# A feature-interaction tower: products made on transposed slots, nine tables looked up by matmul, a plain fp32 second layer

## The chip, the cores and the metric

One core of one Trainium2 chip runs the program. The metric is the device time of one execution in microseconds (us).

## The reference, cut to what matters

```python
e = jnp.stack([tbl_0[ids[:, 0]], ..., tbl_15[ids[:, 15]]], axis=1)      # (2048, 16, 16)
A  = jnp.repeat(r_x0, 16, axis=1)                                       # x: (2048, 39, 16)
Bm = jnp.repeat(e, 39, axis=2).reshape(2048, 16 * 39, 16)
z  = jnp.einsum('bnh,bnd,nk,khd,kd->bkh', A, Bm, alpha, w, hv[..., 0])  # (2048, 16, 16)
h = jnp.concatenate([z.reshape(2048, 256), dense_ctx], axis=1)          # (2048, 272)
h = jnp.maximum(h @ W_top1 + b_top1, 0.0)                               # 272 -> 512
h = jnp.maximum(h @ W_top2 + b_top2, 0.0)                               # 512 -> 256
y = h @ W_top3                                                          # 256 -> 1
```

Sixteen tables of 1000 to 125000 rows of 16 floats are looked up for 2048 batch rows. Every field f of x meets a window of at most 8 neighbouring embedding values ("places"), because the repeat of e over 39 fields is a regular stretch of its 256 values. So for each batch row and head h the products x[f, h] * e[m] are formed for the (f, m) pairs that occur, and they are contracted with a matrix made from alpha, w and hv. Three dense layers follow. All is fp32 in and out.

## The kernel before

The batch is worked in 8 tiles of 256 rows (`NT`, `TB`), each as two halves of 128 rows on the partitions (`BT`).

**Set-up.** Five small tables (`SMALL`) are looked up by matmul. There are 10 rounds, one for each table and half of the batch. In a round TensorE spreads the ids over the partitions (`spread_ids`, L821), ScalarE copies them (`copy_spread`, L652), DVE compares them with row numbers to get one-hots of 125x1024 (`one_hots`, L470; 5 for a table of 1250 rows, 4 for one of 1000, in a ring of 12 buffers), TensorE multiplies the one-hots with three bf16 parts of the table (`look_up`, L838, two parts of 512 columns), ScalarE copies (L664), TensorE turns the result back (L857) and DVE merges it into `emb` (`keep_looked`, L479 and L484). Between rounds the weights are prepared: `cut_alpha`, `split_dense`, `sum_alpha` (L880), `turn_alpha` (L891), `turn_dense` (L916), `make_m` (L900, L903).

**Gathers.** The other 11 tables are gathered by GpSimd from the start: for each tile, 22 indirect DMAs (11 tables, two halves) of 128 rows of 64 bytes (L422). The tile's DVE work waits for them on `gathered`.

**A tile.** x arrives as 128 batch rows with 39 x 16 floats (`x_in`, two buffers). DVE copies the embedding windows into slots (L547, 17 copies) and multiplies them with x, batch on the partitions (L563, ten products of up to 1024 columns; both inputs are in SBUF). The contraction needs the (field, place) pairs on the partitions, so TensorE turns each product (`turn`, L938, 80 transposes of 128x128 a tile), ScalarE copies the PSUM to SBUF (`copy_products`, L747, ten of 128x1024), and TensorE contracts it (`contract`, L953, ten groups of four matmuls side by side in column groups of 32). The order in the tile is `turn` two steps ahead of `contract`, with the MLP's pieces of earlier tiles placed among the steps by the table `MLP_AT`.

**MLP.** Both first layers use a high and a low part of weights and activations in fp32r, three matmuls for each product: the first in `mlp` L977 and L981, the second in L990 (24 matmuls a tile). ScalarE writes h1 and its high part (L764), DVE the low part (`h1_low`, L530). The third layer is plain fp32 (L1001). The last tile's MLP has an order of its own (`last_mlp`, L1011, L1023, L1041).

Queues: the loads go out on SP (16 of them for the first layer's weights), half of the small tables' loads on ScalarE's queue. The tiles 2 to 5 run in a hardware loop on each engine, the others are written out.

Of the kernel before, what the change touches and what calls it, by code (L numbers as in the profile page):

```python
# [14 lines left out]
P = 128  # L39
# [27 lines left out]

MLP_AT = {0: [("L2 1", 2)], 2: [("L3", 2)], 3: [("L1 0", 1)], 4: [("L1 1", 1)], 5: [("L1 2", 1)], 6: [("L1 3", 1)],
          9: [("L2 0", 1)]}
MLP = ["L1 0", "L1 1", "L1 2", "L1 3", "L2 0", "L2 1", "L3"]  # L70

MLP_AT_LAST = {0: [("L2 1", 2)], 2: [("L3", 2)], 3: [(what, 1) for what in MLP[:4]], 5: [("L2 0", 1), ("L2 1", 1)],
               7: [("L3", 1)]}
LAG = 2

SMALL = [13, 14, 9, 1, 15]
GATHERED = [i for i in range(TABLES) if i not in SMALL]

GATHERS = [[i for i in GATHERED if i <= 6], [i for i in GATHERED if 6 < i <= 13], [i for i in GATHERED if i > 13]]
# [16 lines left out]
NHOT = 12  # L96
# [5 lines left out]
CUT_STEP = HALVES_STEP + 4  # L102
DENSE_STEP = CUT_STEP + 2 * PARTS - 1 + 2
W1D_STEP = DENSE_STEP + 2 * PARTS - 1
WEIGHTS_STEP = W1D_STEP + 2
N_SMALL_LOADS = 5
N_WEIGHT_LOADS = 2 * HALF + 4
# [5 lines left out]
def first_embedding(f):  # L113

    first, count, m, step = next(r for r in RUNS if r[0] <= f < r[0] + r[1])
    return m + step * (f - first)


def feature_runs():


    def fits(f, m):
        return 256 * f // F >= m >= 0 and (256 * f + 255) // F < m + R <= EMB
    runs, f = [], 0
    while f < F:
        end = min(F, FC * (f // FC + 1))
        best = (f, 0, 0, 0)
        for step in range(R):
            for m in range(256 * f // F, max(0, 256 * f // F - 2) - 1, -1):
                n = 0  # L130
                while f + n < end and fits(f + n, m + step * n):
                    n += 1
                if n > best[1]:
                    best = (f, n, m, step)
        runs.append(best)
        f += best[1]
    return runs


RUNS = feature_runs()  # L140


def constants():
# [8 lines left out]
    for n in range(16 * F):  # L152
        g, row, f = n // P, n % P, n // 16
        low, high = 16 * n // F, (16 * n + 15) // F
        for d in range(D):
            (below if (16 * n + d) // F == low else above)[row, g, d] = 1.0
        for side, m in enumerate((low, high)):
            slot[row, g, side, R * (f % 8) + m - first_embedding(f)] = 1.0
# [7 lines left out]
    for i in range(2):  # L166
        for part in range(PARTS):
# [3 lines left out]
            "ident": ident, "below": below, "above": above, "slot": slot, "block": block}  # L171


def interaction_tower(nc, dense_ctx, ids, tables, x0, w_top1, b_top1, w_top2, b_top2, w_top3,
                      w, alpha, hv, consts, const_at, out):
    G = FP // 8
    NALPHA = 16 * F
    with ExitStack() as ctx:  # L178
# [10 lines left out]
        assert [table.shape[0] for table in tables] == TABLE_ROWS  # L189
# [17 lines left out]
        half_rows = const_view("half_rows")  # L207
        ident_b = sb("ident_b", [P, P], BF16)
# [5 lines left out]
        w2_hi = sb("w2_hi", [P, N1 // P, N2], F32R)  # L214
        w2_lo = sb("w2_lo", [P, N1 // P, N2], F32R)

        w1d_in = sb("w1d_in", [P, D * N1 // P])
        w1d_part = sb("w1d_part", [P, PARTS, D * N1 // P], BF16)
        w1d_six = sb("w1d_six", [len(W_PARTS) * D, N1], BF16)
        w3_in = sb("w3_in", [P, N2 // P])  # L220
        w3 = sb("w3", [P, N2 // P, 32])
        b1 = sb("b1", [P, N1 // P])
        b2 = sb("b2", [P, N2 // P])
        hv_col = sb("hv_col", [P, 2])
# [910 lines left out]
```

## Time and profile before

| | |
|---|---|
| median of 3 runs | 289.74 us (289.46 to 289.91) |
| span of the profiled execution | 288.3 us |
| busy: TensorE, weight loads, DVE, ScalarE, GpSimd | 233.2, 166.5, 169.7, 150.3, 204.2 us |
| moved by DMA | 9.23 MB, mean 32 GB/s |
| mean granted clock of TensorE | 0.926 of full speed |

The profiled execution is known by its span, from its first instruction to its last; the runs' times hold what lies around a span as well, so that the span stands 1.4 us below their median. Busy time counts an engine's instructions alone; how much of it matters is told by the chain of work that ended last and by the waits. A granted clock of 1.00 is 2.4 GHz.

### The profile page before, as it was taken

Reading aid. Unit: us, or ns where it says so; the run is one execution under the profiler, and the core shown is the slowest. Engines: PE = TensorE matmul, PEld = TensorE weight load, DVE = VectorE, ACT = ScalarE, POOL = GpSimd, SP = SyncE. Lnnn points to the kernel's source line nnn. Section 1 sums busy time; section 2 is a strip of 40 time slices with the busy share of each in tenths; the row PEclk is TensorE's granted clock in tenths of the full one; section 3 lists DMA queues with packets and bytes.
Section 4 is the critical chain, followed back from the end, with each engine's and each line's share of the span. In section 5 each row is a group of like instructions: output and inputs, shape, how many; then the busy total and the mean of one; then the engine's idle time right before and its main releaser. Section 6 shows DMA issues by size and latency. Waiting matters only on the chain.

```text
span 288.3 us, 5607 instructions
## 1 busy us (share of the span) xinstructions
PE 233.2 (81%) x2140; PEld 166.5 (58%) x2140; DVE 169.7 (59%) x352; ACT 150.3 (52%) x246; POOL 204.2 (71%) x180
## 2 busy tenths in 40 slices
PE   0689789999999939984797829783899749795994
PEld 0546456766677727763565627562677437575774
DVE  3699998999956365452828074443818092625423
ACT  2547366767768514842284506742375416555272
POOL 3777777787878787787878777777878777772000
PEclk9999889999999986999599969999599969999798
DMA  5575300000430003000310003000300100000000
GB/s 102 52 153 122 95 8 8 5 7 7 106 100 6 7 6 97 8 7 6 71 32 5 6 5 95 6 5 7 93 7 6 9 5 9 6 7 4 0 2 1
DMA packets 22521, 9.23 MB, mean 32 GB/s; under 512 B 16742, under 2 KB 20070, under 8 KB 22502
## 3 DMA queue, kind: packets, MB, share of 16 engines
q1 hardware_dynamic: 13809, 7.32, 10.0%
q0 software_dynamic: 5632, 1.45, 6.5%
q10 hardware_dynamic: 3061, 0.20, 0.7%
q8 instruction: 13, 0.21, 0.3%
q14 instruction: 6, 0.05, 0.0%
HBM read 8.85 MB, written 0.01 MB: 31 GB/s over the span
## 4 chain that ended last, share of the span: by engine, by line
POOL 70%; issue 19%; PE 6%; DMA 2%; DVE 1%; POOLq 0%; ACT 0%
POOL emb L422 70%; PE turned L938 2%; PE z_banks L953 1%; DMA ids_all<-in_ids 1%; PE shared L990 1%; PE turned L1023 1%; PE shared L1041 1%; DMA emb<-in_tbl,ids_all 1%; DVE prod_ab L563 1%; POOLq L178 0%; PE shared L1001 0%; DVE emb_slot L547 0%; PE turned L1011 0%; DVE h L635 0%; ACT y L774 0%
## 5 line engine op out<-in xcount | busy, mean ns | idle before, releaser
L422 POOL DMA_INDIRECT emb<-in_tbl,ids_all x176 | 204.0, 1159 | 57.0 <-issue 53.3
L747 ACT ACTIVATE prod_t<-turned 128x1024 f32<-128x1024 f32 x80 | 82.5, 1031 | 84.4 <-PE turned L938 83.7
L938 PE MATMUL turned<-const,prod_ab 128*128 128x128 f32 x512 | 75.0, 293 | 38.1 <-DVE prod_ab L563 38.0
L938 PEld LDWEIGHTS turned<-const,prod_ab 128*128 128x128 f32 x512 | 61.9, 151 | 49.2 <-issue 36.9
L563 DVE TENSOR_TENSOR prod_ab<-x_in,emb_slot 128x1024 f32<-128x1024 f32 x64 | 74.2, 1220 | 1.3
L547 DVE COPY emb_slot<-emb 128x32 f32 (+3 forms) x136 | 17.5, 198 | 59.0 <-DMA emb<-in_tbl,ids_all 59.0
L953 PE MATMUL z_banks<-prod_t,m_ab 128*32 128x256 f32 x512 | 43.4, 414 | 0.0
L530 DVE TENSOR_TENSOR h_lo<-h,h_hi 128x512 fp32r<-128x512 f32 x16 | 11.1, 696 | 34.3 <-ACT h_hi L764 34.2
L838 PE MATMUL z_banks<-prod_ab,small_parts 125*96 125x512 bf16 x96 | 28.0, 420 | 2.3 <-DVE prod_ab L470 2.3
L470 DVE TENSOR_SCALAR prod_ab<-prod_t,const 125x1024 bf16<-125x1024 f16 x48 | 20.4, 492 | 2.1 <-ACT prod_t L652 2.0
L764 ACT ACTIVATE h<-shared,b 128x256 f32<-128x256 f32 x28 | 13.3, 475 | 12.1 <-PE shared L981 12.0
L664 ACT ACTIVATE prod_t<-z_banks 96x512 bf16<-96x512 f32 x20 | 11.8, 592 | 13.7 <-PE z_banks L838 13.5
L838 PEld LDWEIGHTS z_banks<-prod_ab,small_parts 125*96 125x96 bf16 x96 | 11.8, 134 | 12.0 <-issue 4.4
L938 PE MATMUL turned<-const,prod_c 128*128 128x128 f32 x128 | 17.4, 278 | 0.0
L563 DVE TENSOR_TENSOR prod_c<-x_in,emb_slot 128x896 f32<-128x896 f32 x16 | 16.8, 1089 | 0.9 <-DVE emb_slot L547 0.2
L938 PEld LDWEIGHTS turned<-const,prod_c 128*128 128x128 f32 x128 | 13.8, 140 | 5.9 <-issue 2.9
L953 PEld LDWEIGHTS z_banks<-prod_t,m_ab 128*32 128x32 f32 x512 | 10.4, 111 | 11.7 <-issue 10.3
L821 PE MATMUL turned<-ident_h,ids_h 128*128 128x128 f16 x80 | 8.0, 265 | 9.8 <-DVE ids_h L457 8.3
L981 PE MATMUL shared<-z_hi,w1z_hi 128*128 128x256 f32 x56 | 14.8, 348 | 0.0
L821 PEld LDWEIGHTS turned<-ident_h,ids_h 128*128 128x128 f16 x80 | 6.8, 122 | 11.9 <-DVE ids_h L457 8.3
L764 ACT ACTIVATE h_hi<-shared,b 128x256 fp32r<-128x256 f32 x28 | 13.3, 475 | 0.0
L981 PE MATMUL shared<-z_lo,w1z_hi 128*128 128x256 f32 x56 | 12.1, 300 | 0.0
(105 smaller groups left out, 235.8 us busy)
## 6 DMA issues: line engine op xcount, KB each, us to landing
x_in<-in_r_x SPq DMA_DIRECT2D x8, 624.0 KB
emb<-in_tbl,ids_all POOLq DMA_INDIRECT x176
prod_ab<-in_W_top SPq DMA_DIRECT2D x16, 32.0 KB
prod_ab<-in_W_top SPq DMA_DIRECT2D x1, 512.0 KB
const<-in_consts SPq DMA_DIRECT2D x1, 496.5 KB, 4.8
small<-in_tbl ACTq DMA_DIRECT2D x4, 39.1 KB
small<-in_tbl SPq DMA_DIRECT2D x4, 39.1 KB
ids_all<-in_ids SPq DMA_DIRECT2D x1, 128.0 KB, 3.1
```

What stands on the lines that cost most here:

```text
L422: pool.indirect_dma_start(emb[:, c, D * s:D * (s + 1)], None, tables[s], bass.IndirectOffsetOnAxis(ids_all[:, c, s:s + 1], 0)).then_inc(ga ...
L470: nc.vector.tensor_scalar(hot[0:ROWS, n % NHOT], ids_b[0:ROWS, r % NIDS], row_of[chunks][0:ROWS, chunk:chunk + 1], None, ALU.is_equal).the ...
L547: nc.vector.tensor_copy(emb_slot[:, p, :, R * f:R * (f + n)].rearrange("p c (f r) -> p c f r", r=R), windows(embeddings, m, n, stride)).th ...
L563: nc.vector.tensor_tensor(to.rearrange("p h (f r) -> p h f r", r=R), rows.unsqueeze(3).broadcast_to([P, n, count, R]), slots.unsqueeze(1). ...
L664: nc.scalar.activation(looked_t[0:n, r % 2, 512 * part:512 * (part + 1)], z_ps[part][0:n], ACT.Copy).then_inc(looked_copied, 1)
L747: nc.scalar.activation(prod_t[:, (STEPS * p + s) % NPROD], turned[s % 2][:], ACT.Copy).then_inc(copied, 1)
L764: last = nc.scalar.activation(to[:, m + i], source[:, i], ACT.Relu, bias=b1[:, m + i:m + i + 1])
L821: last = mm(flat(turned[r % 2])[:, P * c:P * (c + 1)], ids_h[:, HB // P * half + c, i:i + 1].broadcast_to([P, P]), ident_h[:], start=True, ...
L838: last = mm(z_ps[part][0:2 * PARTS * D, :], small_parts[:, at:at + 2].rearrange("p i j d -> p (i j d)"), hot[0:ROWS, n % NHOT, 512 * part: ...
L938: last = nc.tensor.transpose(turned[s % 2][:, q, P * c:P * (c + 1)], slots, ident)
L953: last = mm(z_ps[zt][32 * q:32 * (q + 1), 0:TB], weights, prod_t[:, (STEPS * p + s) % NPROD, q], start=s < 2, stop=s == LAST_OF[zt], tile_ ...
L981: last = mm(to, weights[:, zt, cols], z[:, p, zt], start=False, stop=n == 2 and zt == 1)
```

## The change

- **Layout.** x comes already laid out by (h parity, field) rows of 8 heads x 256 batch rows; one load of 1 MB copies each row of 8 KB to four (or, for the last eight fields, eight) partitions. A tile has five slots A0, A1, B0, B1, C0: 128 partitions of (h parity, field, 4 places; 8 places for C0) by 2048 columns. A ring of 9 such buffers holds x, and 4 more hold products.
- **Embedding.** For each tile TensorE turns the embeddings (`turn_e`, four transposes), ScalarE keeps a high part and DVE a low part (fp32r), and TensorE spreads them to the slots' partitions in two passes with a 0/1 matrix `sel` (`spread_e`, 12 matmuls). The result stays in PSUM.
- **Products.** DVE multiplies x in SBUF by the slot in PSUM, five instructions of 2048 columns; A1, B1 and C0 are written over their x. They are contracted as they are: no transposes, no copies by ScalarE, no slot copies.
- **Look-ups.** Nine tables are looked up by matmul, in 18 rounds, with a ring of 8 one-hots; GpSimd gathers seven tables, 14 indirect DMAs a tile.
- **Loads.** ids, small tables, weights and vectors come one array each, laid out by partition; the constants grow by `sel`.
- **Second layer.** Plain fp32, 8 matmuls a tile in place of 24; `h1_hi`, `h1_low` and their copies go.
- The hardware loop is gone; all 8 tiles are written out.

```diff
-SMALL = [13, 14, 9, 1, 15]
+SMALL = [13, 14, 9, 1, 15, 3, 6, 7, 11]
+FIRST_SPLIT, SECOND_SPLIT = 1, 5
-NHOT = 12
+NHOT = 8
...
         @block.sync
+            def load(g):
+                t, i = divmod(g, XS)
+                if g >= XRING:
+                    sp.wait_ge(slot_used, SLOTS * (t - XRING // XS) + (A1, B1, C0)[i] + 1)
+                rows = slice(XROWS * i, min(XROWS * (i + 1), FP * 2))
+                n = rows.stop - rows.start
+                sp.dma_start(ring[:, g % XRING], x_slots[t, rows].unsqueeze(1).broadcast_to([n, P // n, SLOT_N])).then_inc(
+                    x_loaded[g % XRING], 16)
...
+            for g in range(5):
+                load(g)
+            sp.dma_start(w1z.rearrange("p z n -> p (z n)"), weights_in[:, 0:2 * N1]).then_inc(weights_loaded, 16)
+            sp.dma_start(flat(w2), weights_in[:, 2 * N1:]).then_inc(w2_loaded, 16)
+            sp.wait_ge(split, REST_STEP)
+            load(5)
+            load(6)
             sp.wait_ge(split, W1D_STEP)
             for i, part in enumerate(W_PARTS):
                 sp.dma_start(w1d_six[D * i:D * (i + 1)], w1d_part[:, part]).then_inc(w1d_loaded, 16)
+            sp.wait_ge(alpha_turned, 1)
+            load(7)
+            load(8)
+            for g in range(XRING, XS * NT):
+                load(g)
...
         @block.vector
+            def e_low(t):
+                dve.wait_ge(e_copied, t + 1)
+                nc.vector.tensor_tensor(emb_lo[:], emb_turned, emb_hi[:].bitcast(F32), ALU.subtract).then_inc(e_split, 1)
+            def product(t, s):
+                g = XS * t + s // 2
+                if s in (A0, B0, C0):
+                    dve.wait_ge(x_loaded[g % XRING], 16 * (g // XRING + 1))
+                    dve.wait_ge(e_ready, XS * t + s // 2 + 1)
+                if s in (A0, B0) and t >= PRODS // 2:
+                    dve.wait_ge(slot_used, SLOTS * (t - PRODS // 2) + s + 1)
+                x = ring[:, g % XRING].rearrange("p (h n) -> p h n", h=HALF)
+                nc.vector.tensor_tensor(product_of(t, s), x, emb_slots[s].unsqueeze(1).broadcast_to([P, HALF, TB]),
+                                        ALU.mult).then_inc(prod_ready, 1)
+            def tile(t):
+                product(t, A0)
+                product(t, A1)
+                if t + 1 < NT:
+                    e_low(t + 1)
+                if t == 0:
+                    split_weights()
+                else:
+                    z_low(t - 1)
+                product(t, B0)
+                product(t, B1)
+                product(t, C0)
...
         @block.tensor
+            def turn_e(t):
+                k, p = divmod(t, 2)
+                if t:
+                    pe.wait_ge(e_split, t)
+                for mc in range(2):
+                    pe.wait_ge(gathered[p][mc], 16 * len(GATHERS[mc]) * BT * (k + 1))
+                    for c in range(BT):
+                        last = nc.tensor.transpose(emb_turned[:, mc, P * c:P * (c + 1)],
+                                                   emb[:, BT * t + c, P * mc:P * (mc + 1)], ident)
+                last.then_inc(e_turned, 1)
+            def spread_e(t, i):
+                pe.wait_ge(e_split, t + 1)
+                if t:
+                    pe.wait_ge(prod_ready, SLOTS * (t - 1) + (A1, B1, C0)[i] + 1)
+                if i < 2:
+                    for s in (2 * i, 2 * i + 1):
+                        mm(emb_slots[s], sel[:, s], emb_hi[:, i], start=True, stop=False)
+                        last = mm(emb_slots[s], sel[:, s], emb_lo[:, i], start=False, stop=True)
...
+            def contract(t, s):
+                pe.wait_ge(prod_ready, SLOTS * t + s + 1)
+                x = product_of(t, s)
+                for i in range(2):
...
+                    for q in range(QUADS):
+                        n = QUADS * i + q
+                        last = mm(z_ps[i][32 * q:32 * (q + 1), 0:TB], m_all[:, s, n], x[:, n],
+                                  start=s == A0, stop=s == C0, tile_position=(0, 32 * q))
...
-                    for n, (weights, h) in enumerate([(w2_hi, h1_hi), (w2_lo, h1_hi), (w2_hi, h1_lo)]):
-                        for i in range(N1 // P):
-                            last = mm(shared[0][:, m], weights[:, i, cols], h[:, i],
-                                      start=n == 0 and i == 0, stop=n == 2 and i == N1 // P - 1)
+                    for i in range(N1 // P):
+                        last = mm(shared[0][:, m], w2[:, i, cols], h1[:, i], start=i == 0, stop=i == N1 // P - 1)
...
+            def tile(t):
+                if t >= 2:
+                    mlp("L2 0", t - 2, t % 2)
+                contract(t, A0)
+                if t + 1 < NT:
+                    turn_e(t + 1)
+                if t >= 2:
+                    mlp("L2 1", t - 2, t % 2)
+                contract(t, A1)
+                if t >= 2:
+                    mlp("L3", t - 2, t % 2)
+                if t >= 1:
+                    mlp("L1 0", t - 1, (t - 1) % 2)
+                    mlp("L1 1", t - 1, (t - 1) % 2)
+                contract(t, B0)
+                if t >= 1:
+                    mlp("L1 2", t - 1, (t - 1) % 2)
+                    mlp("L1 3", t - 1, (t - 1) % 2)
+                contract(t, B1)
+                if t + 1 < NT:
+                    spread_e(t + 1, 0)
+                    spread_e(t + 1, 1)
+                else:
+                    mlp("L2 0", t - 1, (t - 1) % 2)
+                    mlp("L2 1", t - 1, (t - 1) % 2)
+                contract(t, C0)
+                if t + 1 < NT:
+                    spread_e(t + 1, 2)
```

## Rows read from the trace of the kernel before

**Rows 1.** The page: busy time of each engine, and the chain that ended last.

```profile
PE 233.2 (81%) x2140; PEld 166.5 (58%) x2140; DVE 169.7 (59%) x352; ACT 150.3 (52%) x246; POOL 204.2 (71%) x180
...
POOL 70%; issue 19%; PE 6%; DMA 2%; DVE 1%; POOLq 0%; ACT 0%
```

**Rows 2.** Groups by line and form: count | busy us, mean ns | idle before.

```profile
L422 POOL DMA_INDIRECT emb<-in_tbl,ids_all x176 | 204.0, 1159 | 57.0 <-issue 53.3 <-DMA ids_all<-in_ids 3.7
L747 ACT ACTIVATE prod_t<-turned 128x1024 f32<-128x1024 f32 x80 | 82.5, 1031 | 84.4 <-PE turned L938 83.7
L938 PE MATMUL turned<-const,prod_ab 128*128 128x128 f32 x512 | 75.0, 293 | 38.1 <-DVE prod_ab L563 38.0
```

**Rows 3.** Waits: who waited for whom, us in total, times, longest.

```profile
DVE emb_slot L547 <- DMA emb<-in_tbl,ids_all: 59.0, 11, 8.6
```

**Rows 4.** The chain that ended last, its end: start us, us, what.

```profile
260.54 2.47 DMA emb<-in_tbl,ids_all
...
280.15 1.38 PE turned L1023 x12
281.53 2.73 PE shared L1041 x24
```

**Rows 5.** Timeline of POOL: start us, us, engine, line, operation, idle before.

```profile
17.47 0.99 POOL L422 DMA_INDIRECT emb<-in_tbl,ids_all  x1 [0.30 <-issue]
...
49.32 1.16 POOL L422 DMA_INDIRECT emb<-in_tbl,ids_all  x1 [0.30 <-issue]
...
55.94 0.94 POOL L422 DMA_INDIRECT emb<-in_tbl,ids_all  x1 [0.30 <-issue]
...
104.52 1.91 POOL L422 DMA_INDIRECT emb<-in_tbl,ids_all  x1 [0.30 <-issue]
...
115.39 0.94 POOL L422 DMA_INDIRECT emb<-in_tbl,ids_all  x1 [0.30 <-issue]
```

**Rows 6.** Timeline of DVE, in the set-up and in two tiles.

```profile
22.45 2.06 DVE L470 TENSOR_SCALAR prod_ab<-prod_t,const 125x1024 bf16<-125x1024 f16 x5
...
55.87 0.42 DVE L479 TENSOR_TENSOR prod_ab<-shared,in_half 128x256 f32<-128x256 f32 x1
...
71.69 1.23 DVE L515 TENSOR_TENSOR w1z_lo<-prod_ab,w1z_hi 128x1024 fp32r<-128x1024 f32 x1
...
74.21 0.69 DVE L523 TENSOR_TENSOR z_lo<-z_sb,z_hi 128x512 fp32r<-128x512 f32 x1
...
104.40 4.63 DVE L563 TENSOR_TENSOR prod_ab<-x_in,emb_slot 128x1024 f32<-128x1024 f32 x4
```

**Rows 7.** Timeline of TensorE: three rounds, fp32 at 128 columns, contractions.

```profile
22.35 1.03 PE L838 MATMUL z_banks<-prod_ab,small_parts 125*96 125x512 bf16 x4
...
24.75 1.24 PE L838 MATMUL z_banks<-prod_ab,small_parts 125*96 125x512 bf16 x5
...
27.58 1.24 PE L838 MATMUL z_banks<-prod_ab,small_parts 125*96 125x512 bf16 x5
...
50.39 0.66 PE L900 MATMUL turned<-whv_diag,alpha_slot 128*128 128x128 f32 x4
50.99 0.44 PE L903 MATMUL turned<-whv_diag,alpha_slot 128*64 128x128 f32 x4
...
54.79 1.04 PE L938 MATMUL turned<-const,prod_c 128*128 128x128 f32 x8
...
277.03 1.14 PE L953 MATMUL z_banks<-prod_t,m_ab 128*32 128x256 f32 x16
```

**Rows 8.** Windows: length, busy time of each engine, TensorE's clock, DMA share, GB/s.

```profile
78.00:79.00 1.00, 1.00 (x16) 0.73 (x14) 1.00 (x2) 0.43 (x2) 1.00 (x1) 1.00 1.02 407
27.00:32.00 5.00, 3.58 (x36) 2.30 (x34) 4.83 (x9) 3.60 (x5) 4.09 (x4) 1.00 0.83 221
...
200.00:210.00 10.00, 6.86 (x44) 5.15 (x45) 8.17 (x14) 3.27 (x6) 8.17 (x7) 0.66 0.25 69
...
240.00:250.00 10.00, 10.00 (x98) 7.09 (x95) 2.96 (x10) 8.11 (x15) 7.56 (x9) 1.00 0.08 7
```

More of the change, by code:

```diff
@@ L113, in first_embedding @@
 def first_embedding(f):
[L115 to L140, printed above, removed]
+    return min(256 * f // F, EMB - R)
 def constants():
@@ L170, in constants, with interaction_tower @@
     return {"rows4": rows[4], "rows5": rows[5], "half_rows": half_rows, "combine": combine,
-            "ident": ident, "below": below, "above": above, "slot": slot, "block": block}
-def interaction_tower(nc, dense_ctx, ids, tables, x0, w_top1, b_top1, w_top2, b_top2, w_top3,
-                      w, alpha, hv, consts, const_at, out):
+            "ident": ident, "below": below, "above": above, "slot": slot, "block": block, "sel": sel}
+def interaction_tower(nc, ids, tables, small_tables, x_slots, weights_in, vectors_in, consts, const_at, out):
     G = FP // 8
-    NALPHA = 16 * F
     with ExitStack() as ctx:
@@ L276, in interaction_tower, with words @@
-        w2 = words(1, 1, 2048 + 2 * N1, N1 // P * N2).rearrange("p (m n) -> p m n", n=N2)
+        emb_hi = sb("emb_hi", [P, 2, TB], F32R)
+        emb_lo = sb("emb_lo", [P, 2, TB], F32R)
+        ring = sb("ring", [P, XRING + PRODS, SLOT_N])
+        def words(slot, at, n):
+            return ring[:].rearrange("p s n -> p (s n)")[:, SLOT_N * slot + at:SLOT_N * slot + at + n]
+        split_chunks = [2 * sum(CHUNKS_OF[i] for i in part)
+                        for part in (SMALL[:FIRST_SPLIT], SMALL[FIRST_SPLIT:SECOND_SPLIT], SMALL[SECOND_SPLIT:])]
@@ L605, in _ @@
                     split_dense()
-            dve.wait_ge(looked_ready, len(SMALL))
-            products(0, 0, False)
-            dve.wait_ge(hot_used, HOTS_BEFORE[-1])
-            dve.wait_ge(looked_ready, NR)
-            products(0, 1, False)
-            with dve.Fori(1, NT // 2 - 1) as k:
-                products(k, 0, True)
-                products(k, 1, True)
-            products(NT // 2 - 1, 0, True)
-            products(NT // 2 - 1, 1, True, last=True)
+            keep_looked(NR - 2)
+            keep_looked(NR - 1)
+            e_low(0)
+            for t in range(NT):
+                tile(t)
             t, p = NT - 1, 1
@@ L1101, in _ @@
-            tile(NT // 2 - 1, 1, 2, False, MLP_AT_LAST)
-            last_mlp()
-_INS = ["dense_ctx", "ids"] + [f"tbl_{i}" for i in range(TABLES)] + [
-    "r_x0", "W_top1", "b_top1", "W_top2", "b_top2", "W_top3", "L0_rec_w", "L0_rec_alpha", "L0_rec_hv"]
+            pe.wait_ge(looked_ready, NR)
+            turn_e(0)
+            for i in range(XS):
+                spread_e(0, i)
+            pe.wait_ge(setup_act, 6)
+            for t in range(NT):
+                tile(t)
+            mlp("L3", NT - 2, (NT - 2) % 2)
@@ new lines, in _, with x_slots, small_chunks @@
+            last_mlp()
+def x_slots(x0):
+    x = np.asarray(x0).reshape(NT, TB, F, H // 2, 2).transpose(0, 4, 2, 3, 1)
+    rows = []
+    for f0, n in FIELDS:
+        part = np.zeros((NT, 2, n, H // 2, TB), np.float32)
+        part[:, :, 0:min(n, F - f0)] = x[:, :, f0:min(f0 + n, F)]
+        rows.append(part.reshape(NT, 2 * n, SLOT_N))
+    return np.concatenate(rows, axis=1)
+def small_chunks(tables):
+    parts = np.zeros((P, sum(2 * CHUNKS_OF[i] for i in SMALL), D), np.float32)
+    at = 0
+    for i in SMALL:
+        n = CHUNKS_OF[i]
+        parts[0:ROWS, at:at + 2 * n] = np.asarray(tables[i]).reshape(2, ROWS, n, D).transpose(1, 2, 0, 3).reshape(ROWS, 2 * n, D)
+        at += 2 * n
+    return parts.reshape(P, -1)
```

545 lines of the change are left out of this document (218 added, 327 removed).

## The prediction

> **What bounds the kernel now.** I read the page first. GpSimd (POOL) is busy 71% of the span, TensorE more, but the chain that ended last is 70% POOL at L422 and 19% "issue" [rows 1]; the reader is to see that the chain is the queue of gathers, not the busiest engine. By line, L422 is 176 indirect DMAs of 1.159 us [rows 2] with about 0.3 us between them [rows 5], so 1.46 a piece and about 257 us, from 4.2 to 261.5. DVE lost 59.0 us waiting for them [rows 3], tile after tile. The last gather is issued at 260.54 and lands 2.47 us later [rows 4]; what follows is the last tile and the last MLP. So the time is gathers, plus a tail of about 25 us. Inside a tile TensorE turns the products (512 transposes for two of the three chunks) and ScalarE copies them back (80 copies of 1.03 us) [rows 2]; both are long, but hidden under the gathers from about 100 us on.
>
> A gather does not always take the same. With DVE idle it takes 0.94, so 1.24 with its issue (at 115.39) [rows 5]. Beside the products of L563 it takes 1.91 (at 104.52, beside the four from 104.40) [rows 5, 6]: it starts 0.12 into a 1.16 us product and ends 0.87 after the next begins, as if it stood still until the product it met was over. Beside the one-hots of the set-up the pitch from 17.47 to 49.32 is 31.85/22 = 1.45 [rows 5].
>
> **The change, part by part.**
> *Gathers.* Nine tables are looked up by matmul, not five, so 7 x 16 = 112 gathers remain. The set-up keeps DVE in one-hots to about 81 us (below), at pitch 1.45: ten gathers by 17.47 and 44 more by 81. The other 58 run beside the new products. These read x from SBUF and the embedding from PSUM. The nearest row: the gather at 55.94 starts under a DVE multiply of L479 that reads PSUM and SBUF (55.87 to 56.29) and still takes 0.94 [rows 5, 6]. So I take 1.24 each: 58 x 1.24 = 72, done by 153, landed by 156. The bound from above is a gather that waits out each product, one for each 2.2 us (a rival, below).
> The Trainium skill, "SBUF — State Buffer", section "Who interferes with whom", says the same of ports: a DVE instruction with one SBUF input, outside the two-port modes, does not contend with GpSimd; one with two does with a GpSimd instruction that reads SBUF. This trace agrees (0.94 beside L479, 1.91 beside L563). By that rule the sum is the one below; without it, that of rival C.
>
> *Set-up.* Before, rounds 1 to 9 end and the first tile's transposes begin at 54.79 [rows 7]. A round with five chunks takes 27.58 - 24.75 = 2.83 on TensorE, one with four 24.75 - 22.35 = 2.40 [rows 7]; DVE's five one-hots take 2.06 [rows 6] with two merges behind them, a little less than TensorE. Eight rounds come in: 1250-row tables give five chunks, 1000-row ones four, so two of five and six of four: 5.7 + 14.4 = 20.1. Splitting the second group of tables adds some 3 us of DVE, of which I let 1 through (the ring of one-hots, now 8, holds 1.6 rounds of lead); make_m's halves add 1. So 76.9. DVE's other edits here (fewer memsets, a bigger constant load of 0.9 MB, one load where there were many) I cost at nothing: the first round waits for the ids' spread and ScalarE's copy, and ScalarE loses its queue of table loads. If that cover is gone, the 0.4 MB more of constants costs 1 us at 407 GB/s [rows 8].
> Then a serial hand-over: last merge, four transposes, ScalarE's high part, DVE's low part, the first spread. At 0.7 for each pass over 512 columns (the 0.69 at 74.21) [rows 6], 0.13 a transpose (1.04 for 8) and 0.115 for a two-pass matmul of 256 columns (1.38 for 12) [rows 4, 7], with hand-overs, 4.4. Products start at 81.3.
>
> *A tile on DVE.* A product of 1024 columns repeats every 1.14 (4.63 for four, the last one's end included) [rows 6]; 2048 columns at the same slope, 2.21. Five are 11.05. The low parts of z and of the embedding add 0.65 each. Sum 12.4; the 17 slot copies go.
> *A tile on TensorE.* Gone: 80 transposes of 0.13, 10.4 us. A contraction is as before, 0.57 for eight instructions (1.14 for 16) [rows 7]: ten are 5.7. Spreads: 12 x 0.115 = 1.4; four transposes 0.5; first layer 28 x 0.115 = 3.2; third layer 0.4. The second layer in plain fp32 is 8 matmuls of two instructions each, where there were 24. No row shows one at full width with 256 columns. Below: 0.15, the pitch at 128 columns (four in 0.60, from 50.39 to 50.99) [rows 7]. Above: 0.285, a contraction's four side by side counted singly. Doubling 0.15 counts the weight load twice, so I take 0.24: 3.8 a tile (2.4 to 4.6) against 24 x 0.115 = 2.8 before. Sum 15.0, over DVE's 12.4: TensorE sets the pitch.
> *The order inside a tile.* After the first spread of the tile (time 0): A0 done on DVE at 2.3, TensorE reaches its contraction at 4.0; its transposes of the next tile end at 5.6, the high part at 6.3, the low at 7.0, z's low at 7.6, B1 at 12.1; TensorE reaches B1 at 13.3. So DVE keeps about 1 us of lead, and no wait is on the path while TensorE runs at full clock. ScalarE, at some 6 us, is far from it. What is queued behind turn_e's wait for the gathers is everything on TensorE; at tile 6 it comes to that wait at about 173.5, and the gathers landed at 156: 17 us of slack.
> *x loads.* Now 24 of 1 MB. A load ran at 407 GB/s in its best stretch [rows 8], 2.6 us; at half that, 5.2. Loads 7 to 23 wait behind DVE's split of the dense weights in tile 0, so from about 91; 17 x 5.2 ends at 180, and each keeps three tiles of lead. Cost nothing; covered by TensorE's 15 us for 3 MB.
> *Tile by tile.* Tile 0: DVE's 11.05 + 0.65 and split_weights, 2.5 (1.23 for 1024 columns [rows 6], five short passes ahead of it taken as the same again), 14.2; TensorE is half idle there, and half-idle stretches show a granted clock of 0.66 [rows 8], near the low level: 1.4 for one contraction and one spread at half speed. Tile 1 (no second layer): DVE, 12.8 with its wait for the low part. Tiles 2 to 6: 5 x 15.0 = 75. Tile 7: no spreads, but two second layers: 18.9 from its first spread to its last contraction. The tail before: from 278.1, where the last contractions' 16 end [rows 7], to 288.3, 10.2; the second layer of L1041 took 2.73 [rows 4], now 3.8; a third layer more: 11.7.
> Sum: 81.3 + 15.6 + 12.8 + 75 + 18.9 + 11.7 = 215.3 of span. The span before is 288.3, the median 289.74, so 1.4 lies around it: 216.7, say **217**.
>
> **The rivals.**
> *B, TensorE packs better.* If the second layer goes at 0.15 and contractions back to back overlap more, DVE's 12.4 sets the pitch: 5 x 2.6 less, 204. For it: DVE is only 2.6 below; against: 1.14 for two contractions back to back [rows 7] is no better than twice 0.57.
> *C, products block gathers anyway.* A gather that starts under a product waits for its end: one for each 2.21 while DVE multiplies, so 5 in 11.05 and the other 9 of a tile in idle time, 11.2: 22.3 a tile once the lead (54 gathers at 81 where tile 2 needs 42) is used, at tile 5. The last lands near 187, and 43 us of tile 6's rest, tile 7, tail and surroundings follow: 230. Against: the 0.94 at 55.94. It decides from a mean pitch of (173.5 - 2.5 - 81.3)/58 = 1.55 on.
> *D, the clock.* If waits for DVE keep TensorE's clock at the 0.66 of the stretches in which it was half idle (200 to 210) [rows 8], a tile takes 20 and more: 5 x 5 more, 242. Against: whenever TensorE has work without a gap the clock is 1.00 from 240 to 250 [rows 8], and it has here.
> *E, slower than before: the x loads.* Each 8 KB row is sent to four or eight partitions, which no row shows. If that cost a multiple, loads 7 to 23 set the end: with 17 from 91 and the last needed at about 200, from 6.4 us each on, and 289.7 is passed at 6.4 + 73/17 = 10.7 us a load, 98 GB/s. The stretch from 27 to 32, x and weights mixed, had 221 GB/s at 0.83 busy [rows 8]; so little.
>
> **How the numbers follow.** Forecast 0.73, its own range 207 to 227 (set-up +-5, second layer -7 to +4, tile 0 and the hand-over +-2); B 0.10; C 0.09; D 0.05; E 0.03. The range of 8 in 10 takes in B and C and leaves D and E: 203 to 232. About 0.2% (0.6 us) is what a measurement can tell from no change. All but E are far faster: faster 0.96, same 0.01, slower 0.03.
>
> **What would show it.** The chain of the changed kernel should run over TensorE from about 110 on, not over POOL; gathers beside products near 0.95; POOL done near 153; the first product near 81; five tiles of about 15 us with the clock at 1.00 and DVE waiting briefly for the spreads; full-width fp32 instructions of about 0.24 pitch. I am wrong if POOL or the x loads end the chain, if DVE runs without gaps in tiles 2 to 6, or if the set-up ends past 86.

## The result, and the profile after

The changed kernel takes 215.17 us, median of 4 runs (213.95 to 215.88), beside 289.83 (289.46 to 290.27) for the kernel before: a ratio of 0.741, 95% interval 0.739 to 0.744. The prediction was 217.0 (203 to 232). The span of the profiled execution is 214.1 us, 1.8 below its own time of 215.88 and 1.1 below the median. The times of all versions are of runs in the faster of two states that the program shows; one run of the last experiment (211.85 us) was in the slower state and is left out.

The page of the changed kernel: busy time, the chain that ended last, and TensorE's clock in 40 slices of 5.35 us.

```profile
PE 185.6 (87%) x1800; PEld 124.4 (58%) x1800; DVE 165.0 (77%) x217; ACT 82.3 (38%) x166; POOL 115.5 (54%) x116
...
PE 49%; DVE 1%; ACT 0%; issue 0%
...
PEclk9999969999889996958999999999999999999999
```

POOL has left the chain [rows 1]; TensorE holds what is shown of it (the first half, a dense net of short waits, is not followed). All engines work less than before: TensorE by 47.6 us, POOL by 88.7.

The group of the gathers: count | busy us, mean ns | idle before.

```profile
L352 POOL DMA_INDIRECT emb<-in_tbl,ids_all x112 | 115.3, 1029 | 36.5 <-issue 33.8
```

A gather's mean fell from 1159 ns [rows 2] to 1029, and DVE no longer stands waiting for gathers [rows 3]. POOL's timeline (start, us), beside DVE's products:

```profile
118.34 1.36 POOL L352 DMA_INDIRECT emb<-in_tbl,ids_all  x1 [0.30 <-issue]
120.00 0.94 POOL L352 DMA_INDIRECT emb<-in_tbl,ids_all  x1 [0.30 <-issue]
...
151.29 0.94 POOL L352 DMA_INDIRECT emb<-in_tbl,ids_all  x1 [0.30 <-issue]
```

DVE's timeline, from the first product to the last tile:

```profile
82.82 4.49 DVE L467 TENSOR_TENSOR ring<-ring,turned 128x2048 f32<-128x2048 f32 x2 [1.38 <-PE turned L852]
...
98.75 4.49 DVE L467 TENSOR_TENSOR ring<-ring,turned 128x2048 f32<-128x2048 f32 x2 [1.42 <-PE turned L852]
...
111.55 4.49 DVE L467 TENSOR_TENSOR ring<-ring,turned 128x2048 f32<-128x2048 f32 x2 [0.25 <-issue]
117.59 0.69 DVE L455 TENSOR_TENSOR emb_lo<-turned,emb_hi 128x512 fp32r<-128x512 f32 x1 [1.55 <-ACT emb_hi L642]
118.20 0.68 DVE L449 TENSOR_TENSOR z_lo<-z_sb,z_hi 128x512 fp32r<-128x512 f32 x1
118.80 6.68 DVE L467 TENSOR_TENSOR ring<-ring,turned 128x2048 f32<-128x2048 f32 x3
126.25 4.49 DVE L467 TENSOR_TENSOR ring<-ring,turned 128x2048 f32<-128x2048 f32 x2 [0.77 <-issue]
...
184.97 4.49 DVE L467 TENSOR_TENSOR ring<-ring,turned 128x2048 f32<-128x2048 f32 x2 [0.77 <-issue]
```

The gather at 120.00 lies wholly inside the three products from 118.80 and takes 0.94, where one beside the old products took 1.91 [rows 5, 6]. The starts of the A0 products give the pitch: 126.25 - 111.55 = 14.70, and (184.97 - 111.55)/5 = 14.68 over the five tiles. In each DVE stands 1.55 for the high part of the embedding and 0.77 ahead of A0: it is not the bound. Windows show what is (length, busy us of TensorE, weight loads, DVE, ScalarE, POOL, then clock, DMA share, GB/s):

```profile
90.00:100.00 10.00, 6.75 (x58) 3.42 (x59) 8.54 (x5) 0.54 (x2) 7.56 (x9) 0.66 0.63 173
...
110.00:180.00 70.00, 70.00 (x748) 48.70 (x741) 58.96 (x35) 21.77 (x58) 32.17 (x34) 1.00 0.74 197
```

From 110 to 180 TensorE is busy without a gap, at a granted clock of 1.00 (2.4 GHz). Its timeline over one tile, with the lines between the large pieces left out (the view ends inside the last group):

```profile
126.55 1.07 PE L869 MATMUL z_banks<-ring,m_all 128*32 128x256 f32 x16
127.55 0.39 PE L855 MATMUL turned<-emb_hi,sel 128*128 128x256 f32 x1
...
128.13 1.89 PE L908 MATMUL shared<-h,w 128*128 128x256 f32 x8
129.95 1.07 PE L869 MATMUL z_banks<-ring,m_all 128*32 128x256 f32 x16
130.95 0.66 PE L839 MATMUL turned<-const,emb 128*128 128x128 f32 x4
131.44 1.89 PE L908 MATMUL shared<-h,w 128*128 128x256 f32 x8
133.26 1.07 PE L869 MATMUL z_banks<-ring,m_all 128*32 128x256 f32 x16
134.27 0.43 PE L918 MATMUL shared<-h,w 128*32 128x64 f32 x16
134.63 0.28 PE L894 MATMUL shared<-dense_t,w1d_six 96*128 96x256 bf16 x1
...
136.36 1.07 PE L869 MATMUL z_banks<-ring,m_all 128*32 128x256 f32 x16
137.36 0.28 PE L894 MATMUL shared<-dense_t,w1d_six 96*128 96x256 bf16 x1
...
139.09 1.07 PE L869 MATMUL z_banks<-ring,m_all 128*32 128x256 f32 x16
140.09 0.39 PE L851 MATMUL turned<-emb_hi,sel 128*128 128x256 f32 x1
...
141.23 0.64 PE L869 MATMUL z_banks<-ring,m_all 128*32 128x256 f32 x8
```

On an engine that never stops, the start of one group to the start of the next is what a group costs; the durations shown overlap. From contraction C0 at 126.55 to the next at 141.23 that gives five contractions 5.01 (1.00 for 16 instructions), the plain fp32 second layer 2 x 1.82 = 3.64, the first layer 2 x 1.73 = 3.46, the spreads 0.58 + 1.14 = 1.72, the four transposes 0.49, the third layer 0.36: 14.68 in all.

| term | predicted | measured |
|---|---|---|
| start of the first product | 81.3 | 82.82 |
| tile 0 | 15.6 | 15.93 |
| tile 1 | 12.8 | 12.80 |
| tiles 2 to 6 | 75.0 | 73.42 |
| tile 7 to the end of the last contraction (203.14) | 18.9 | 18.17 |
| tail to the end of the span | 11.7 | 11.0 |
| span | 215.3 | 214.1 |

### The profile page after: what moved, and what is told of

It is laid out like the page before. It is cut to its first block, busy times and chain, and to the rows that moved or that the text cites. A ratio compares the mean times of both kernels' runs of the same rounds, so it can differ in the third digit from the quotient of the medians.

```text
span 214.1 us, 4348 instructions
## 1 busy us (share of the span) xinstructions
PE 185.6 (87%) x1800; PEld 124.4 (58%) x1800; DVE 165.0 (77%) x217; ACT 82.3 (38%) x166; POOL 115.5 (54%) x116
## 4 chain that ended last, share of the span: by engine, by line
PE 49%; DVE 1%; ACT 0%; issue 0%
PE z_banks L869 15%; PE shared L908 11%; PE shared L898 8%; PE shared L894 2%; PE turned L851 2%; PE shared L951 2%; PE shared L918 1%; PE turned L839 1%; PE turned L940 1%; PE turned L852 1%; PE turned L855 1%; DVE ring L467 1%; PE turned L856 1%; PE turned L928 0%; DVE h L528 0%; ACT alpha_slot L671 0%
## 5 line engine op out<-in xcount | busy, mean ns | idle before, releaser
L352 POOL DMA_INDIRECT emb<-in_tbl,ids_all x112 | 115.3, 1029 | 36.5 <-issue 33.8
L467 DVE TENSOR_TENSOR ring<-ring,turned 128x2048 f32<-128x2048 f32 x40 | 89.3, 2282 | 6.9 <-issue 4.1
L869 PE MATMUL z_banks<-ring,m_all 128*32 128x256 f32 x640 | 44.6, 397 | 7.6 <-DVE ring L467 7.6
L735 PE MATMUL z_banks<-ring,small_parts 125*96 125x512 bf16 x164 | 45.8, 402 | 4.6 <-DVE ring L397 4.6
L397 DVE TENSOR_SCALAR ring<-ring,const 125x1024 bf16<-125x1024 f16 x82 | 35.4, 491 | 5.3 <-PE z_banks L735 4.4
L735 PEld LDWEIGHTS z_banks<-ring,small_parts 125*96 125x96 bf16 x164 | 18.8, 128 | 18.2 <-issue 5.1
L557 ACT ACTIVATE looked_t<-z_banks 96x512 bf16<-96x512 f32 x36 | 21.3, 593 | 20.2 <-PE z_banks L735 20.0
L908 PE MATMUL shared<-h,w 128*128 128x256 f32 x112 | 26.5, 381 | 0.0
L908 PEld LDWEIGHTS shared<-h,w 128*128 128x128 f32 x112 | 20.3, 190 | 3.0 <-ACT h L661 0.4
L545 ACT ACTIVATE ring<-turned 128x1024 f16<-128x1024 f32 x18 | 18.1, 1014 | 2.6 <-PE turned L718 2.4
## 6 DMA issues: line engine op xcount, KB each, us to landing
ring<-in_x SPq DMA_DIRECT2D x24, 1024.0 KB, 12.4
```

Source lines behind the costliest of these rows:

```text
L352: pool.indirect_dma_start(emb[:, c, D * s:D * (s + 1)], None, tables[s], bass.IndirectOffsetOnAxis(ids_all[:, c, s:s + 1], 0)).then_inc(ga ...
L397: nc.vector.tensor_scalar(hot[0:ROWS, n % NHOT], ids_b[0:ROWS, r % NIDS], row_of[chunks][0:ROWS, chunk:chunk + 1], None, ALU.is_equal).the ...
L467: nc.vector.tensor_tensor(product_of(t, s), x, emb_slots[s].unsqueeze(1).broadcast_to([P, HALF, TB]), ALU.mult).then_inc(prod_ready, 1)
L545: nc.scalar.activation(ids_b[:, r % NIDS], flat(turned[r % 2]), ACT.Copy).then_inc(spread_copied, 1)
L557: nc.scalar.activation(looked_t[0:n, r % 2, 512 * part:512 * (part + 1)], z_ps[part][0:n], ACT.Copy).then_inc(looked_copied, 1)
L735: last = mm(z_ps[part][0:2 * PARTS * D, :], small_parts[:, at:at + 2].rearrange("p i j d -> p (i j d)"), hot[0:ROWS, n % NHOT, 512 * part: ...
```

## The experiments

Theory: (1) the gathers run freely because the products now read one input from SBUF and one from PSUM; (2) with them out of the way TensorE sets the tile's pitch, DVE being about 1.5 to 2 us below it; (3) nine tables are needed for the gathers to end in time. Rivals: the gathers are off the chain only because there are fewer of them; DVE or the x loads are the bound; the new layout did it alone.

**What the PSUM operand is worth.** ScalarE, with time to spare, copies the spread embedding to SBUF and the products read it there.

```diff
-                nc.vector.tensor_tensor(product_of(t, s), x, emb_slots[s].unsqueeze(1).broadcast_to([P, HALF, TB]),
+                nc.vector.tensor_tensor(product_of(t, s), x, emb_sb[:, s].unsqueeze(1).broadcast_to([P, HALF, TB]),
                                         ALU.mult).then_inc(prod_ready, 1)
...
+                    nc.scalar.activation(emb_sb[:, 2 * i:2 * i + 2], turned[0][:, 2 * i:2 * i + 2], ACT.Copy).then_inc(e_kept, 1)
```

> ScalarE copies the spread slots from PSUM to SBUF and the products read both inputs from SBUF; the rest is as changed. Theory (a gather waits out a product that has both inputs in SBUF, and only such a one): gathers beside products come at a pitch of about 2.2 us, POOL ends near 187 us where it ended at 152, the chain goes back over POOL, 229 to 232 us. Rival (the gathers' speed has nothing to do with where the product reads): gathers stay at 0.95 us, and the time is 215 to 218, the copies' 0.65 us showing in tiles 0 and 1 alone.

Measured: 234.74 us (234.09 to 235.63), above the 229 to 232 expected. The ratio to the kernel before is 0.809 [0.806, 0.812]; here and below it is taken against runs of that kernel made beside the experiment, with the 95% interval in brackets. DVE's products, then POOL, then the page's chain:

```profile
133.92 6.69 DVE L469 TENSOR_TENSOR ring<-ring,emb_sb 128x2048 f32<-128x2048 f32 x3
142.00 4.49 DVE L469 TENSOR_TENSOR ring<-ring,emb_sb 128x2048 f32<-128x2048 f32 x2 [1.38 <-issue]
```
```profile
134.18 2.84 POOL L354 DMA_INDIRECT emb<-in_tbl,ids_all  x1 [0.30 <-issue]
137.33 1.90 POOL L354 DMA_INDIRECT emb<-in_tbl,ids_all  x1 [0.30 <-issue]
139.53 1.90 POOL L354 DMA_INDIRECT emb<-in_tbl,ids_all  x1 [0.30 <-issue]
141.73 0.94 POOL L354 DMA_INDIRECT emb<-in_tbl,ids_all  x1 [0.30 <-issue]
...
189.49 0.94 POOL L354 DMA_INDIRECT emb<-in_tbl,ids_all  x1 [0.30 <-issue]
```
```profile
POOL 65%; PE 16%; issue 15%; DMA 2%; POOLq 1%; DVE 0%; ACT 0%
```

The products take as long as before (6.69 beside 6.68 for three). The gathers lock to their pace: 139.53 - 137.33 = 2.20. The one at 134.18 ends at 137.02, 0.9 after the second product's start near 136.1: as if it stood until the product it met was over, and then needed its 0.9. Only a gather that begins under a product is held: the one at 141.73 begins 0.27 before the product at 142.00, overlaps it and takes 0.94. The last gather leaves 38 us later (189.49, not 151.29), and POOL is the chain again. The kernel is 19.6 us slower. Of the 19.4 between the profiled spans (233.5 and 214.1), 16.9 are gone when TensorE comes to tile 7's transposes (191.93, not 174.99); in the other 2.5, behind them, the copies and a granted clock of 0.93 may count too. The Trainium skill, "SBUF — State Buffer", "Who interferes with whom", says that a DVE instruction with two SBUF inputs contends with a GpSimd instruction that reads SBUF, and that one with a single SBUF input does not. With one change of place and the same arithmetic the trace agrees (0.94 beside 1.90).

**How many tables.** `SMALL` is cut to eight and to five, all else as changed; and the kernel before gets the nine, with its old tiles.

```diff
-SMALL = [13, 14, 9, 1, 15, 3, 6, 7, 11]
+SMALL = [13, 14, 9, 1, 15, 3, 6, 7]      # eight
+SMALL = [13, 14, 9, 1, 15]               # five
...
 # the kernel before, its h2 and y placed in used-up buffers for room:
-SMALL = [13, 14, 9, 1, 15]
+SMALL = [13, 14, 9, 1, 15, 3, 6, 7, 11]
```

> Eight tables looked up, eight gathered: table 11 (four chunks) goes back to GpSimd. Theory (the gathers have some 17 us of slack, and a table is worth 16 of them): the set-up is 4.8 us shorter, but 76 gathers are left at 78 us, the last lands near 175, and TensorE comes to it at 170: 5 us of wait, 215 to 216.5 us in all. Rival (the gathers don't matter any more): 210.4 us.

> The changed kernel with five tables looked up by matmul and eleven gathered, as before. Theory (before, the gathers set the end, and the four more look-ups take that away): products start near 61 us, 136 gathers are left then at 1.25 us, the last lands near 234 and 40 us follow: 274 us. Rival (the new form of the tiles brings the gain, the look-ups little): 215 less the 21 us of eight rounds, 194 to 200.

> The kernel before with nine tables looked up and seven gathered, all else as before (h2 and y share memory with tables and weights that are done with). Theory (without the gathers, the old tiles are bound by TensorE: ten times 1.02 of transposes and 0.57 of contraction, 3.2, 2.8 and 0.4 of MLP, 22.3 us): set-up ends near 86 us, for eight rounds more and the longer queues of table loads, then 15.9 + 19.1 + 6 x 22.3 and a tail of 10: 262 to 272 us. Rival (the gathers were all that mattered): 215 to 230 us.

| | old tiles | new tiles |
|---|---|---|
| five tables by matmul | 289.83 | 273.31 (272.68 to 275.2), 0.944 [0.940, 0.949] |
| eight | not run | 217.34 (216.49 to 218.54), 0.748 [0.745, 0.752] |
| nine | 267.19 (266.33 to 267.37), 0.922 [0.918, 0.926] | 215.17 |

With five tables and new tiles the chain still ends over the last gather, then the last tiles:

```profile
227.87 2.34 DMA emb<-in_tbl,ids_all
230.94 2.96 PE shared L905 x8
```

With nine tables and old tiles the gathers end at 174, and TensorE is the bound. Its page:

```profile
PE 239.7 (91%) x2336; PEld 171.5 (65%) x2336; DVE 187.3 (71%) x402; ACT 166.5 (63%) x270; POOL 136.6 (52%) x116
...
PE 83%; DVE 8%; ACTq 5%; ACT 1%; issue 1%; DVEq 0%
```

"New tiles" is all of the change but the count of tables: the layout, the loads, the written-out loop, the plain fp32 second layer. Each part alone gives 17 or 23 us and runs into the other's bound; together they give 75, nearly twice the sum. With eight, which took longer than the 215 to 216.5 expected, the products start 5 to 7 us earlier (76.01; with nine, 80.67 to 82.82) but TensorE's transposes for tile 6 wait for a gather. Its timeline, and the page's row of the gathers (count, median us from issue to landing):

```profile
160.41 0.69 PE L839 MATMUL turned<-const,emb 128*128 128x128 f32 x2 [5.59 <-DMA emb<-in_tbl,ids_all]
```
```profile
emb<-in_tbl,ids_all POOLq DMA_INDIRECT x128, 6.5
```

The gather waited for was issued at 151.55: it took 8.8 to land, where the last one of before took 2.47 [rows 4]. Eight tables may lose by the x loads that fill the queues, or by the number of gathers. So eight tables ran with nine x loads as well (the cut of the next experiment):

> Eight tables by matmul, and x loaded nine times in place of 24 (later tiles multiply old x, so the products are not the reference's). With eight tables and 24 loads TensorE stood 5.6 us for a gather that was issued at 151.55 and landed at 160.4; the median from issue to landing was 6.5 us there, and 2.4 with nine tables and nine loads. Theory: the x loads lengthen the gathers' landing, and that is most of what eight tables lose. Then the median landing is 2.4 again, the wait at the turning of tile 6 goes (154.0 against 154.4), and the last gather, issued at 171.7, lands at 174.1, where TensorE wants it 14.7 after 154.4, at 169.1: a wait of 5 is left, in place of turning tile 7 at 177.7 it is turned at 174.1, so 3.6 less than 217.3: 213 to 215. Rival: the landing does not matter, as the last issue sets the end, and the loads cost nothing here either, as with nine tables (214.45 beside 215.17): 216.5 to 217.5.

Measured: 216.07 (215.16 to 216.23, 6 runs), 0.746 [0.743, 0.749]. Gathers from 110 to 175 (median to landing last), the last issue, and TensorE:

```profile
emb<-in_tbl,ids_all POOLq DMA_INDIRECT x50, 2.3
```
```profile
170.48 0.94 POOL L350 DMA_INDIRECT emb<-in_tbl,ids_all  x1 [0.30 <-issue]
```
```profile
152.81 0.44 PE L841 MATMUL turned<-const,emb 128*128 128x128 f32 x2 [0.26 <-DMA emb<-in_tbl,ids_all]
...
172.86 0.69 PE L841 MATMUL turned<-const,emb 128*128 128x128 f32 x2 [5.14 <-DMA emb<-in_tbl,ids_all]
```

The loads do lengthen the landing: without them the median is 2.3, where it is 7.0 in the same stretch of the run with all loads (over the whole runs 2.5 and 6.5), and tile 6's wait shrinks to 0.26, as the theory said. But the wait moves to tile 7, whose last gather is only issued at 170.48, and the half of a second layer behind that wait takes 3.41 in the chain, at a granted clock of 0.50 (1.2 GHz), where 1.73 is usual at 1.00. Of the 1.3 us between the medians the intervals (0.743 to 0.749, 0.745 to 0.752) settle nothing; the time lies between the two forecasts, 0.4 below the rival's. With or without the loads TensorE stands over 5 us for a gather, so it is mostly the number of gathers that eight tables lose by. The ninth costs 5 to 7 us of set-up and gives that back and about 2 more; the intervals of eight and nine just miss each other (0.7447 to 0.7517, 0.7386 to 0.7442).

**Which engine sets the pitch.** DVE gets one more low part per tile; the second layer is halved on TensorE (two of its four terms left out, so that its sums are not the reference's); x is loaded nine times instead of 24 (later tiles multiply old x; DVE waits for the last use of a buffer in place of its load).

```diff
+    nc.vector.tensor_tensor(spare_lo[:], emb_turned, emb_hi[:].bitcast(F32), ALU.subtract)   # DVE twice
...
-    for i in range(N1 // P):                                                                # half
+    for i in range(2):
...
-    for g in range(XRING, XS * NT):                                                         # nine loads
-        load(g)
```

> DVE makes the embedding's low part twice in each tile, 0.62 us more of DVE, on the way to the z low part and B0. Theory (TensorE sets the pitch, DVE has about 1 us of lead at B1): tiles 2 to 6 stay at 14.7 us, tiles 0 and 1 and the hand-over take 0.6 more each: 216 to 217.3 us. Rival (DVE's chain sets it): 0.62 in each of eight, 220 us.

> Leaves out half of the second layer's matmuls (four of eight) for all tiles but the last. Theory (TensorE sets the pitch of tiles 2 to 6): 1.73 us less in each of tiles 2 to 6, a pitch of 12.95 where it was 14.68, and twice 1.73 in tile 7: 203 us. Rival (DVE's chain of products and low parts sets the pitch): 14.7 a tile as before, 211 to 215 us.

> Leaves out the x loads 9 to 23 (tiles 3 to 7 multiply what lies in the ring), so 15 of 24 MB. Theory (x loads cost nothing, TensorE's 14.7 us a tile cover them): 215 us, within 1 us. Rival (loads that run without a gap for 60 us hold up gathers, products or TensorE): at least 2 us less.

DVE twice: 216.72 (214.75 to 217.18), 0.745 [0.740, 0.750]. Half: 204.57 (203.11 to 204.83), 0.706 [0.703, 0.709]. Nine loads: 214.45 (213.73 to 215.72), 0.741 [0.738, 0.745]. The pitch with DVE's 0.60 more is 14.76 (112.48, 127.24), so seven eighths of it vanish in DVE's waits. Half a second layer takes 1.74 from TensorE (each of its two pieces 0.95 from start to start, where it was 1.82). The pitch is then 13.27, by the timeline of DVE in that run, and not the 12.95 expected:

```profile
122.44 4.48 DVE L467 TENSOR_TENSOR ring<-ring,turned 128x2048 f32<-128x2048 f32 x2 [0.25 <-issue]
...
135.71 2.29 DVE L467 TENSOR_TENSOR ring<-ring,turned 128x2048 f32<-128x2048 f32 x1 [0.23 <-issue]
```

So TensorE sets the pitch until 1.4 us are gone from it; then DVE, with 12.4 of work and 0.9 of waits in its tile, begins to hold it up (TensorE stands 0.22 a tile for B0's product). The 15 loads left out change nothing in the time: the pitch stays 14.68 (124.04, 138.72).

**The second layer in fp32r.** The plain fp32 is replaced by three fp32r products; this run uses the high parts in all three and takes DVE's subtraction for h1's low part along, so that it has the split form's instructions and times, not its sums.

```diff
-    for i in range(N1 // P):
-        last = mm(shared[0][:, m], w2[:, i, cols], h1[:, i], start=i == 0, stop=i == N1 // P - 1)
+    for n, (weights, h) in enumerate([(w2_hi, h1_hi)] * 3):
+        for i in range(N1 // P):
+            last = mm(shared[0][:, m], weights[:, i, cols], h[:, i], ...)
```

> The second layer of tiles 0 to 6 is again 24 fp32r matmuls, with ScalarE's high part and DVE's low part of h1; the high parts stand in for the low ones in the matmuls, and the weights' low part is not made, so only the work's time is that of the split form. Theory (TensorE saves 0.7 us a tile, but DVE's 1.15 us more makes its chain, 4.5 + 1.5 + 1.25 + 6.65 + 1.15, the longer one): 15.0 a tile, 216 to 219 us. Rival (TensorE alone counts, plain fp32 is a loss): 0.7 a tile less, 210 to 211 us.

Measured: 212.73 (212.07 to 214.74), 0.736 [0.731, 0.741]. The theory's 216 to 219 was wrong; the rival's 0.7 a tile and 210 to 211 is nearer. The split costs DVE 1.23 more a tile and yet the pitch is 152.69 - 138.58 = 14.11:

```profile
138.58 4.47 DVE L471 TENSOR_TENSOR ring<-ring,turned 128x2048 f32<-128x2048 f32 x2
...
151.54 1.23 DVE L489 TENSOR_TENSOR h<-h,h_hi 128x1024 f32<-128x1024 f32 x1 [0.38 <-ACT h_hi L671]
152.69 4.48 DVE L471 TENSOR_TENSOR ring<-ring,turned 128x2048 f32<-128x2048 f32 x2
```

I had kept DVE's 1.55 wait for the high part as a fixed part of its tile. It is TensorE's lateness: the second layer's first half stands ahead of the transposes that the high part is made from. In fp32r that half is shorter, 12 instructions in 1.52 where 8 of plain fp32 hold 1.82, and DVE's wait shrinks to 0.23. TensorE is still without a gap (70.00 us busy from 110 to 180). So in this kernel plain fp32 is the dearer form, by 0.57 a tile; the pitches show it, while the intervals of the two times just overlap (0.731 to 0.741, 0.739 to 0.744).

**The weights split before the products.** `split_weights`, which DVE does in tile 0, is put between the last look-ups; once as it is and once with ten one-hots in place of eight.

```diff
-                if t == 0:
-                    split_weights()
-                else:
+                if t:
                     z_low(t - 1)
...
+            split_weights()
             keep_looked(NR - 2)
```

> The split of the dense weights moves from tile 0 to DVE's wait of 3.7 us ahead of the last merges. Theory (in tile 0 DVE sets the pace, and TensorE's wait of 4.6 us there costs it its clock): 2.5 us less of DVE and about 1.4 us less of TensorE at the low clock, 211 to 212 us. Rival (TensorE's later work absorbs it, or DVE's wait is no free place): 214 to 216.

> As the run with the earlier split, and the ring of one-hots has 10 places, not 8. Theory (TensorE's and DVE's waits for each other in the set-up, 4.6 and 4.4 us in all, come in part from the short ring): 0.5 to 2 us less than the run with the earlier split. Rival (the waits come from DVE's other steps, whatever the ring): the same as that run within 0.3 us.

Measured: 212.31 (211.13 to 212.56), 0.730 [0.728, 0.733], and 212.06 (211.19 to 213.72), 0.733 [0.730, 0.736]. The first time is just above the expected 211 to 212, but the way is not the expected one. Windows of the first of the two:

```profile
78.00:88.00 10.00, 6.98 (x48) 4.05 (x48) 7.11 (x5) 0.95 (x2) 7.57 (x8) 0.66 0.80 213
88.00:98.00 10.00, 7.87 (x68) 4.22 (x72) 8.95 (x5) 1.32 (x4) 7.57 (x8) 0.66 0.64 216
```

The clock still falls, and earlier (0.66 from 78 to 98), so tile 0 is only 1.5 shorter (14.42) and tile 1 is 0.85 longer (13.65): 0.65 won where the step was. In the second run the clock is 0.66 only to 88 (then 0.83), tile 0 takes 13.80 and tile 1 12.78: 2.15 won. So the step is worth 0.65 in one execution and 2.15 in the other. The rest of the 3.5 between the two profiled spans of the first run and of the changed kernel is the first product, at 79.98 instead of 82.82, ahead of which the move only added work. In runs with the changed kernel's set-up that start lies anywhere from 80.67 to 82.82. How much of that rest is the move's stays open. The ring of ten makes no difference to the time: its intervals overlap the first run's.

**The two together.** Split early, ten one-hots, and a true three-product second layer for tiles 0 to 6 (high and low parts of w2 and h1, all in memory that the look-ups have left).

```diff
+    nc.vector.tensor_tensor(w2_lo[:], w2[:], w2_hi[:].bitcast(F32), ALU.subtract)
+    nc.vector.tensor_tensor(h1_lo[:], h1, h1_hi[:].bitcast(F32), ALU.subtract).then_inc(h_low, 1)
+    for n, (weights, h) in enumerate([(w2_hi, h1_hi), (w2_lo, h1_hi), (w2_hi, h1_lo)]):
```

> The changed kernel with the dense weights' split ahead of the last merges, a ring of 10 one-hots, and the second layer of tiles 0 to 6 in full as high and low parts in fp32r. Theory (the split form takes 14.1 us a tile where plain fp32 takes 14.7, and the two gains add): 212.1 less 5 x 0.57 and about 0.6 in tile 7: 208 to 209.5 us. Rival (DVE, 13.5 of 14.1 busy in the split form, loses elsewhere what TensorE saves): 211 to 213 us.

Measured: 209.15 (207.55 to 210.39, 5 runs), 0.721 [0.717, 0.725]: about 6 us below the changed kernel, as expected, and the fastest version here that computes everything. The pitch is 163.97 - 149.83 = 14.14, so 5 x 0.54 = 2.7 of it is the second layer.

```profile
149.83 4.48 DVE L478 TENSOR_TENSOR ring<-ring,turned 128x2048 f32<-128x2048 f32 x2
...
163.97 4.48 DVE L478 TENSOR_TENSOR ring<-ring,turned 128x2048 f32<-128x2048 f32 x2
```

## Why the prediction was right, point by point

The path was the forecast one: POOL off the chain, TensorE setting the tile. That the sum came within 1.2 us of the span is in part luck: the start and tile 0 were 1.8 too low together, the later terms 3.0 too high.

- **Gathers.** 1.24 each beside the new products was right, and for the reason given: the same products with both inputs in SBUF hold a gather 1.90 and give 234.7. That run is rival C's mechanism, and its price of 230 was 4.7 short. The last gather started at 151.29 where I had it done by 153. Mis-sized was its landing, taken as 3 us: beside the x loads a gather lands later (8.5 us in the median in the run with half a second layer, from 110 to 155, as against 2.4 with nine loads; no median is at hand for the changed kernel itself). Tile 7's transposes come 23.7 us after that last start (174.99), and cover it.
- **Set-up.** 81.3 against 82.82 in the profiled execution, and 80.67, 80.68 and 81.05 in three experiments whose work ahead of the first product is the same or nearly so (half a second layer, nine loads, fp32r). The last merge is at 79.4 (76.9 predicted), the hand-over 3.45 (4.4): two errors that cancel in part. What the set-up lost more than I let through was TensorE's side: DVE waits 2.22, 0.97, 3.70 and 1.19 for it between 66 and 79, where the turning of alpha and `make_m` stand between the last rounds.
- **TensorE sets the tile.** Right; the pitch was 14.68, not 15.0, by terms that moved both ways. Contractions back to back cost 1.00 for 16 instructions, not 1.14 (0.7 less a tile; rival B's packing, in part); plain fp32 1.82 for 8, so 0.228 an instruction, not 0.24 (0.16 less); the spreads 1.72, not 1.4, and the first layer 3.46, not 3.2 (0.6 more), since each series of them behind another kind of matmul takes 0.1 to 0.2 more than its count times 0.115. The forecast had plain fp32 1.0 a tile dearer than the split form (3.8 against 2.8); it is 0.57. Rival B's pitch of DVE's 12.4 is not reached even with half a second layer: 13.27. That this run took 204.57, B's 204, is chance: in its profiled execution five tiles give 7.1 us, where B had 13; tile 7 and the tail, with their halved layers, give 3.4 and an earlier start 2.2.
- **DVE.** 2.2 a product (2.20) and 0.6 a low part: right. Its lead of "about 1 us" at B1 was 1.1: the product ends near 138.0 and TensorE comes to it at 139.09. In tiles 2 to 6 none of its waits stood on the path.
- **The x loads, rival E.** Nothing in the time, as costed: without 15 of them 214.45, 0.741 as well. But I had not seen what they do to the gathers (above). They ran slower than the 407 GB/s of [rows 8], at 275 GB/s with the DMA share at 1.03 from 110 to 120, but three tiles of lead covered it.
- **Tile 0 and rival D.** The clock did fall where I said it might: 0.66 from 90 to 100, TensorE waiting for DVE. It cost tile 0 its 1.4: the last contraction ahead of the spread took 1.86 in place of 1.00, the spread 1.70 in place of 1.14. From 110 on, with no gap, the clock is 1.00. That 0.66 was the right figure is in part luck: other half-idle stretches of the kernel before show 0.83 (130 to 140) and 0.86 (160 to 170).

## What to carry to other kernels

When two engines take turns as the bound, the parts of a change can be worth far more together than alone (17 + 23 became 75): cost each part against the bound that is left when the other is made. An input in PSUM instead of SBUF costs DVE's product nothing here and frees the gathers beside it. And a wait of the engine that is not the bound isn't a fixed part of its work: it shrinks when the bound gets shorter.

## What the runs showed of the hardware that was not expected

- Loads of 1 MB on SP's queue lengthen the landing of gathers on POOL's, though a gather moves only 128 rows of 64 bytes: with eight tables 7.0 us in the median from 110 to 175 (8.8 for the one that TensorE waits for) beside 2.3 without those loads. The DMA engines' share is 1.03 there from 110 to 140; how the queues share them isn't shown.
- A short DVE subtraction with both inputs in SBUF holds a gather as well: the one at 118.34 starts inside the low part of z (118.20, 0.68 us) and takes 1.36. Two others, at 90.31 (1.12) and 104.24 (1.29), start inside such subtractions too. Again only a gather that begins under it is held: the one at 132.51 begins before the subtraction at 132.88, is still going when it starts, and takes 0.94.
- The same set-up scatters by 2 us between programs that share it (first product at 80.67 to 82.82). In the execution shown the granted clock is 0.83 from 20 to 30 and 0.87 from 50 to 60; what decides it isn't shown: a run with 0.83 in the same stretch from 20 to 30 starts at 80.67.
- Plain fp32, 8 instructions of 256 columns at full width, takes 2.96 behind a wait for the last gather (230.94, above), where the granted clock is 0.50 until 233, and 1.73 in the chain of a tile where TensorE has no gap and the clock is 1.00.
